# Turning the softmax maxima of sixteen heads in block-diagonal form

### What does this kernel compute?

```
scores = q @ k.T / sqrt(16) (+ sigmoid(et_gate) * time_bias + is_gate, in self-attention)
attn   = softmax(scores)          # over the keys, for every head and query
out    = (attn @ v) @ Wo.T + bo
```

### Which lines change?

VectorE writes the maxima as bf16 in block-diagonal form: 512 columns in 4 blocks of 128, and block i holds in column 32 g + i the maximum of head i of group g, with zeros elsewhere. Four bf16 transposes turn the blocks, and ScalarE copies 512 columns to `mt`, whose 32-row strip g has in its columns of block i only that head's maximum. The shift of a bank is then one matmul of 32 rows of `mt`, 512 columns, with a stationary operand of -1. GpSimd no longer builds `negsel`; it sets `minus` to -1, and VectorE casts one more identity.

```diff
-        negsel = sb("negsel", [P, H, P], BF16)
+        ident_bf = sb("ident_bf", [P, P], BF16)
+        minus = sb("minus", [P, P], BF16)
...
-        a.mx = sb("mx", [P, GROUPS, ROWS])
-        a.mt = sb("mt", [P, P], BF16)
+        a.mx = sb("mx", [P, PER_BANK * (P + 1)], BF16)
+        a.mt = sb("mt", [P, PER_BANK * P], BF16)
...
             def shifted(t, pair):
 
+                for g in (2 * pair, 2 * pair + 1):
+                    r = slice(ROWS * g, ROWS * (g + 1))
+                    ins = pe.matmul(scores[:, g, :], minus[r, :], t.mt[r, :], start=False, stop=True,
+                                    skip_group_check=True)
+                return ins
+
+            def turn_maxima(to):
+
                 for idx in range(PER_BANK):
-                    for g in (2 * pair, 2 * pair + 1):
-                        ins = pe.matmul(scores[:, g, idx * P:(idx + 1) * P], negsel[:, g * PER_BANK + idx, :],
-                                        t.mt[:, :], start=False, stop=True, skip_group_check=True)
+                    ins = pe.transpose(to.bitcast(BF16)[:, idx * P:(idx + 1) * P], a.mx[:, idx * P:(idx + 1) * P],
+                                       ident_bf[:, :])
                 return ins
...
-            pe.wait_ge(s["negsel_done"], 1)
...
-                    turn(bank[1], flat(a.mx[:, :, :]), 1).then_inc(s["mt_ps_a"], 1)
+                    turn_maxima(bank[1]).then_inc(s["mt_ps_a"], 1)
...
-                    turn(bank[1], flat(a.mx[:, :, :]), 1).then_inc(s["mt_ps_b"], 1)
+                    turn_maxima(bank[1]).then_inc(s["mt_ps_b"], 1)
...
-                act.activation(t.mt[:, :], src[:, 0:P], ACT.Copy).then_inc(s["mt_" + n], 1)
+                act.activation(t.mt[:, :], src.bitcast(BF16)[:, 0:PER_BANK * P], ACT.Copy).then_inc(s["mt_" + n], 1)
...
-            pool.memset(a.mx[:, :, :], 0.0)
+            pool.memset(minus[:, :], -1.0)
+            pool.memset(a.mx[:, :], 0.0)
...
-            pool.wait_ge(s["first_in"], 16)
-            pool.tensor_tensor(negsel[:, :, :].rearrange("p (g n) k -> p g n k", g=GROUPS),
-                               ident.rearrange("p (g r) -> p g r", r=ROWS)[:, :, 0:PER_BANK].unsqueeze(3)
-                               .broadcast_to([P, GROUPS, PER_BANK, P]),
-                               neg_one[:, :].unsqueeze(2).unsqueeze(3).broadcast_to([P, GROUPS, PER_BANK, P]),
-                               ALU.mult).then_inc(s["negsel_done"], 1)
...
-                dve.tensor_reduce(t.mx[:, 2 * pair:2 * pair + 2, 0:PER_BANK],
+                at = t.mx.rearrange("p (i c) -> p i c", c=P + 1)[:, :, 0:P].rearrange("p i (g r) -> p g i r", r=ROWS)
+                dve.tensor_reduce(at[:, 2 * pair:2 * pair + 2, :, 0],
                                   scores[:, 2 * pair:2 * pair + 2, :].rearrange("p g (h k) -> p g h k", k=P),
                                   AX_X, ALU.max).then_inc(s["max_" + n + str(pair)], 1)
...
+            dve.tensor_copy(ident_bf[:, :], ident)
```

More of the change, by code:

```diff
@@ L58 @@
 SEMS = (
-    "first_in small_in banks_set wqk_in wvo_in wcross_in gate_in up_in down_in init_done negsel_done sig_tanh bias_done w_high w_split "
+    "first_in small_in banks_set wqk_in wvo_in wcross_in gate_in up_in down_in init_done sig_tanh bias_done w_high w_split "
     "wq_rounded wq_scaled wt_filled wt_high wt_split "
```

### What did one profiled run look like?

One profiled execution on the slowest core, in us unless ns is written; L12 is line 12 of the kernel. 1 busy time (PEld: TensorE's weight loads), 2 busy tenths in 40 slices (PEclk: granted clock), 3 DMA queues, 4 the chain that ended last, 5 costly groups with the idle time before them and its releaser, 6 DMA issues.

```text
span 511.1 us, 17831 instructions; the slowest of 8 cores (506.4 to 511.1 us)
## 1 busy us (share of the span) xinstructions
PE 418.6 (82%) x6116; PEld 318.5 (62%) x6116; DVE 388.6 (76%) x987; ACT 332.9 (65%) x627; POOL 193.8 (38%) x319
## 2 busy tenths in 40 slices
PE   2697888888888978787898888888888898787873
PEld 2486766767666866565676666666666666564542
DVE  3877887878765233759889988999899899887880
ACT  2388888889898666436567666766576666654232
POOL 2113123132101242113466436644654564455421
PEclk9999999999999999889999999999999999998995
DMA  8911111111070210000010011011101100000000
GB/s 227 316 61 23 13 12 24 13 20 17 12 187 12 26 40 24 22 22 3 24 32 24 11 35 33 2 33 34 32 3 34 32 13 1 13 12 5 8 12 21
DMA packets 42327, 19.03 MB, mean 37 GB/s; under 512 B 34048, under 2 KB 40192, under 8 KB 42112
## 3 DMA queue, kind: packets, MB, share of 16 engines
q1 hardware_dynamic: 42240, 17.90, 14.0%
HBM read 13.70 MB, written 4.19 MB: 35 GB/s over the span
## 4 chain that ended last, share of the span: by engine, by line
PE 38%; DVE 19%; issue 18%; ACT 18%; POOL 3%; DMA 2%; ACTq 1%; DVEq 1%; SPq 0%; POOLq 0%
PE scores L297 11%; DVE mx L959 6%; ACT scores L607 6%; ACT e L582 5%; PE work L291 5%; PE work L343 4%; PE work L281 4%; PE scores L310 3%; PE work L349 2%; DMA small_sb<-small 2%; POOL xq L888 2%; ACT q L572 2%; PE scores L349 1%; PE work L467 1%; PE work L337 1%
## 5 line engine op out<-in xcount | busy, mean ns | idle before, releaser
L959 DVE TENSOR_REDUCE mx<-scores 128x8 f32<-128x1024 f32 x64 | 77.3, 1210 | 15.7 <-PE scores L310 15.7
L582 ACT ACTIVATE e<-scores 128x1024 f32<-128x1024 f32 x64 | 63.7, 1022 | 6.3 <-PE scores L327 6.2
L297 PE MATMUL scores<-wgu,xqt 128*128 128x352 f16 x384 | 64.0, 318 | 1.7 <-ACT xqt L740 1.7
L297 PEld LDWEIGHTS scores<-wgu,xqt 128*128 128x128 f16 x384 | 37.8, 99 | 21.7 <-issue 2.3
L572 ACT ACTIVATE q<-work,qk_scale 128x256 f16<-128x256 f32 x96 | 40.1, 471 | 10.5 <-PE work L519 9.7
L467 PE MATMUL work<-wdn,hqt 128*128 128x256 f16 x288 | 38.1, 282 | 9.4 <-ACT hqt L767 9.4
L827 POOL TENSOR_TENSOR wnorm<-wnorm,wmagic 128x384 f32<-128x384 f32 x12 | 12.0, 1000 | 78.1 <-DVE wnorm L1038 78.1
L337 PE MATMUL work<-e,v 128*32 128x128 f32 x1024 | 39.6, 282 | 2.0 <-ACT e L582 1.1
L767 ACT ACTIVATE hqt<-work 128x768 f16<-128x768 f16 x32 | 24.2, 807 | 22.6 <-PE work L349 22.6
L327 PE MATMUL scores<-mt,negsel 128*128 128x128 bf16 x512 | 38.2, 224 | 0.0
L467 PEld LDWEIGHTS work<-wdn,hqt 128*128 128x128 f16 x288 | 26.9, 100 | 16.5 <-issue 11.7
(11 more groups left out here) (162 smaller groups left out, 1081.7 us busy)
## 6 DMA issues: line engine op xcount, KB each, us to landing
wraw<-w_ffn SPq DMA_DIRECT2D x3, 768.0 KB, 15.2
xt_a<-xt SPq DMA_DIRECT2D x4, 512.0 KB, 14.5
x_o<-x SPq DMA_DIRECT2D x16, 128.0 KB, 2.3
ctx_dram<-ctx SPq DMA_DIRECT2D x16, 128.0 KB, 3.0
wraw<-ctxt SPq DMA_DIRECT2D x4, 512.0 KB, 5.9
att<-ctx_dram SPq DMA_DIRECT2D x16, 128.0 KB, 2.4
out<-y_sb SPq DMA_DIRECT2D x16, 128.0 KB, 1.7
wself<-w_self SPq DMA_DIRECT2D x2, 512.0 KB, 7.4
```

Of the source, the lines that this page charges most:

```text
L297: ins = pe.matmul(to[:, 0:width], lhs[:, x_part, c, :], w(w_part, c), start=(c == 0 and n == 0), stop=(c == KC - 1 and n == len(PARTS) - 1))
L582: act.activation(t.e[:, 2 * pair:2 * pair + 2, :, :].rearrange("p g h n -> p (g h n)"), scores[:, 2 * pair:2 * pair + 2, :].rearrange("p g ...
L959: dve.tensor_reduce(t.mx[:, 2 * pair:2 * pair + 2, 0:PER_BANK], scores[:, 2 * pair:2 * pair + 2, :].rearrange("p g (h k) -> p g h k", k=P) ...
```

### How long did it take before?

| | before |
|---|---|
| median of 3 runs | 512.82 us (512.8 to 514.27) |
| the profiled execution's own time | 512.68 us |
| its span, slowest core | 511.1 us |
| PE busy | 418.6 us (82%), 6116 matmuls |
| DVE busy | 388.6 us (76%) |
| ACT busy | 332.9 us (65%) |
| POOL busy | 193.8 us (38%) |
| reductions to `mx` (64) | 77.3 us |
| transposed copies to `mt` (32) | 8.9 us, 278 ns each |
| shift matmuls (512) | 38.2 us, 224 ns each |

### What did the forecast say?

The prediction took a loop of ScalarE and the reduction feeding it to bound the first stage, and waits from the maxima through VectorE the second: 512.8 + 5.7 - 1.7 - 0.9 - 0.5 = 515.4 us, range 511.0 to 518.5 us.

### Did it help?

New time over old: 1.031, so slower.

The kernel after takes 528.96 us (median; 528.4 to 531.23) beside 513.41 us for the kernel before: slower, with a ratio of 1.031 and a 95% interval of 1.0273 to 1.0347. That is 15.5 us more, where 2.6 us more had been forecast; the time lies far above the range.

A forecast was written before the change was run, and what follows sets the result against it.

The forecast's parts named there:

- the shift was held to be off the path in the first stage: First stage: TensorE's shift is not on ScalarE's loop, since the exponential starts without any wait for it; no term in the sum.
- the second stage was put at zero: Second stage: copy delays ScalarE by 0.41 us, but the exponential waits 0.36 us for a shift that gets shorter; zero.
- The longer copy on the first stage's loop: First stage, ScalarE: copy grows from 0.28 to about 0.60 us and starts later; +0.41 us a tile, +5.7 us for 14.
- the way named as the strongest to the other side: Longer copy vanishes in the 0.88 us ScalarE idles before it, giving 509.7 us; chance of faster by over 0.3%: 0.22.
- The start, 1.7 us saved: Program start: without GpSimd's masks beside VectorE's scaling, bias and first scores come about 1.7 us sooner.
- The first and the last tile of the stage, 1.4 us saved: First stage: first tile's shifts save about 1.0 us, less 0.1 for transposes; last tile, bound by TensorE, saves 0.5 us.

### Why was the prediction wrong?

**The main cause.** The change costs 15.5 us (528.96 against 513.41 us), and more than half of it goes by TensorE's granted clock. With only the shift's matmuls changed back to 128 rows, the kernel took 520.37 us and the mean clock went from 0.948 to 0.983: 8.6 us. The longer copy on ScalarE accounts for nearly all the rest: lengthened to 512 columns alone in the kernel before, it took 520.51 us against 513.83 us, 6.7 us more. The two add up to 15.3 us.

**The step that failed: the shift was held to be off the path in the first stage, and the second stage was put at zero, so that a shorter shift cost nothing in either.** The row read for the first stage was right, since the exponential there waits for no shift in either kernel. But the sum had no term for what the shorter shift does to the engine. Before the change no core fell below 2.4 GHz between 56 and 176 us, the first stage without its start; after it every core spent 10 to 24 us there at 1.2 GHz. In such a stretch the projection to queries and keys, 0.82 us at full clock, took 1.49 us, the next scores came late, and a step from one tile to the next took 10.0 to 10.6 us in place of 9.7 to 9.9 us. The stages show where this cost: against the same kernel with the shift over 128 rows, the 15 steps of the first stage took 149.1 in place of 147.2 us, the first four steps of the second 70.7 in place of 67.1 us (with 14 to 17 us at half clock on every core, in place of 0 to 7 us), and its next eleven 194.7 in place of 194.0 us (medians of the cores). So more of this fell into the second stage than into the first, most of it just behind the passage between them.

The shift's form, 32 rows by 512 columns, is not enough to bring the clock down: with zero-adding matmuls put in beside the same light shift, no core was at half clock between 56 and 176 us, and the kernel took 524.9 us in spite of the added work. The copy is not the reason either: with the light shift and a short copy the clock was 0.947 and the time 522.84 us. What in TensorE's work the clock answered to stays open, since the added matmuls also filled its idle time.

**The longer copy on the first stage's loop, 0.41 us a tile and 5.7 us for 14 tiles: right.** The copy measured 0.597 us (forecast 0.60), and it began 0.54 us after the first transpose (forecast 0.54). At full clock a step went from 9.44 to 9.85 us (medians). With the clock kept by the wide shift, the 15 steps of the first stage took 147.2 us against 141.3 us, 5.9 us more. So the way named as the strongest to the other side, that the copy vanishes in ScalarE's idle time, fell as well.

**The second stage at zero: wrong.** Its first four steps went from 66.4 to 70.7 us and the next eleven from 192.1 to 194.7 us. Most of the first part is the clock: with the wide shift the four steps took 67.1 us. The second part is about half the longer copy, which was said to cost nothing there because the exponential waited for the shift anyway: made alone in the kernel before, it took the eleven steps to 193.3 us, and the three cores of the kernel after that kept full clock there took 193.3 to 193.4 us too. The other five had 3 to 7 us at half clock there and took 194.4 to 195.4 us.

**The start, 1.7 us saved: too large.** VectorE's scaling, 2.76 us in the row that was read, fell to 0.41 us once GpSimd built no masks beside it. The first bias on ScalarE began at 14.4 us in place of 15.7 us in the median of the cores, 1.3 us sooner, and the first copy of the maxima 1.0 us sooner; on the slowest core ScalarE first waited for a load of weights, until 15.16 us.

**The first and the last tile of the stage, 1.4 us saved: wrong.** The step from the first copy to the second took 10.0 us after and 9.8 us before (medians of the cores). On the slowest core the products of the second pair then waited 0.53 us for the bias that ScalarE writes ahead of them, which the longer copy had delayed, so the shortened shifts no longer counted. The passage from the last tile's copy to the first of the second stage took 31.9 us against 31.8 us.

### What carries over to other kernels?

Taking work off TensorE was not free here, even where that work was off the path. The clock before the change gave no warning, as it was at 1.00 on every core in most of the first stage. So a forecast of zero for such a change wants a second case beside it: the stage at half clock, priced from rows at that level, and a look at what would then finish last. When a lighter form of an operation makes a kernel slower, putting work back as matmuls that add zero is a quick test of whether the clock is behind it. And a saving on an engine that has idle time to spare, paid with a longer copy on the engine that sets the loop, was paid tile by tile: 0.41 us a step at full clock.

### What did the runs show of the hardware?

The granted clock in a stretch was 1.00 or 0.50, with means between where the level changed inside a window. The stretch at half clock shown above came after TensorE had idled 0.88 us, but the kernel before idles up to 1.15 us ahead of the same matmuls and stays at full clock between 56 and 176 us; the length of one idle stretch alone does not tell the two apart. From the kernel before, core 0:

```profile
134.93 0.52 PE L362 MATMUL work<-small_sb,wnorm 128*128 128x128 f32 x3 [1.15 <-DVE ctx L971]
```

TensorE's busy time does not either: in 120 us of the first stage it was 101.66 us with the clock at 0.93 and 101.35 us with the clock at 1.00, since a matmul at half clock is busy for longer. The Trainium skill, "TensorE: Matmul & The Clock Gate", in its Part 1 under "What's actually happening", says: "the default state is throttled, and activity releases the throttle." The runs agree with the second half: with the matmuls added, the clock of that stretch was back at 1.00 on all cores.

Two shift matmuls of 32 rows and 512 columns on different rows of the array took 0.39 us together, two of 128 rows 0.60 us. The Trainium skill, "TensorEngine Tiling (Array Packing)", under "Key Properties", says that different tiles of the array can run matmuls in parallel; the 0.21 us between the two agrees.

A VectorE operation of 256 columns took 2.76 us beside GpSimd's mask building and ended 0.16 us after it (14.67 and 14.51 us). Without the masks it took 0.41 us; so it did on core 2 of the kernel before, where it began at 14.15 us and the masks had ended at 13.76 us.
